# Issuing the transfers of the rows of maxima from ScalarE instead of SyncE in an eight-core attention and expert kernel

**Profile.** How to read it: one execution, slowest core, us unless ns; L and a number is a source line. 1 busy time by engine, 2 the same in 40 slices (tenths; PEclk the granted TensorE clock), 3 DMA queues, 4 the chain that set the end, 5 groups by cost and what they waited for, 6 DMA issues and landing times.

```text
span 1202.9 us, 25355 instructions; the slowest of 8 cores (1168.2 to 1202.9 us)
## 1 busy us (share of the span) xinstructions
PE 932.3 (77%) x9862; PEld 592.9 (49%) x9862; DVE 762.2 (63%) x1539; ACT 564.9 (47%) x881; POOL 284.9 (24%) x484
## 2 busy tenths in 40 slices
PE   3368978797998999964896388999868956963869
PEld 3368974343544554453794012222247933641448
DVE  4744536778777877556544788888357375545744
ACT  2134455365554555632443147777843412422663
POOL 2444561576410100213144000000002311100100
PEclk9689988698999999975897579999978977956989
DMA  7411131221211110140002301100041124103113
GB/s 218 96 32 34 39 91 13 39 29 20 29 19 27 24 21 16 38 123 25 12 30 77 46 11 24 19 15 2 1 125 34 33 64 132 33 1 103 37 53 112
DMA packets 61789, 57.06 MB, mean 47 GB/s; under 512 B 11015, under 2 KB 45928, under 8 KB 61672
## 3 DMA queue, kind: packets, MB, share of 16 engines
q1 hardware_dynamic: 56144, 44.43, 16.3%
q0 software_dynamic: 3584, 7.35, 2.1%
q10 hardware_dynamic: 1944, 3.66, 1.0%
HBM read 33.38 MB, written 11.21 MB: 37 GB/s over the span
## 4 chain that ended last, share of the span: by engine, by line
PE 50%; DVE 26%; issue 6%; ACT 5%; DMA 5%; SPq 4%; POOL 1%; another core or an unknown queue 1%; ACTq 1%; DVEq 1%; POOLq 0%
DVE negmax L2781 13%; PE pO L1766 8%; PE banks L1416 6%; PE pO L1432 6%; PE banks L1709 5%; PE banks L1731 5%; SPq L788 2%; PE pO L1780 2%; PE banks L1689 2%; DMA QS<-max_rows 2%; PE pO L1283 2%; DVE XN L2249 1%; PE banks L1556 1%; PE pO L1569 1%; PE banks L1312 1%
## 5 line engine op out<-in xcount | busy, mean ns | idle before, releaser
L2781 DVE TENSOR_REDUCE negmax<-banks 128x2 f32<-128x1024 f32 (+4 forms) x384 | 397.1, 1065 | 118.4 <-PE banks L1709 65.7
L2137 ACT ACTIVATE XN<-banks 128x1024 f32<-128x1024 f32 x160 | 163.5, 1027 | 97.3 <-PE banks L1689 57.3
L1709 PE MATMUL banks<-KS,QS 48*128 48x512 bf16 x704 | 134.5, 395 | 48.3 <-DVE negmax L2781 21.4
L1731 PE MATMUL banks<-QS,KS 51*128 51x512 bf16 (+3 forms) x768 | 124.0, 354 | 36.3 <-DVE negmax L2781 24.8
L2056 ACT ACTIVATE hidden<-banks,prod 128x256 f32<-128x256 f32 x196 | 79.6, 476 | 117.1 <-PE banks L1416 81.1
L1416 PE MATMUL banks<-XSS,W1S 128*128 x436 | 91.2, 311 | 28.5 <-DVE W1S L2652 11.6
L1709 PEld LDWEIGHTS banks<-KS,QS 48*128 48x128 bf16 x704 | 33.4, 95 | 159.6 <-issue 91.5
L2137 ACT ACTIVATE PT<-banks 128x1024 f32<-128x1024 f32 x80 | 82.0, 1025 | 57.5 <-PE banks L1689 31.3
L2137 ACT ACTIVATE PT_more<-banks 128x1024 f32<-128x1024 f32 x80 | 82.1, 1026 | 50.8 <-PE banks L1689 29.3
L1766 PE MATMUL pO<-XN,VJ 128*32 128x256 f32 (+1 forms) x1472 | 103.6, 361 | 0.4 <-ACT XN L2137 0.3
L1432 PE MATMUL pO<-W_all,hidden 128*128 x784 | 99.6, 283 | 0.2 <-issue 0.2
(11 more groups left out here) (326 smaller groups left out, 1495.8 us busy)
## 6 DMA issues: line engine op xcount, KB each, us to landing
W_all<-in_L_ffn_W_dram SPq DMA_DIRECT2D x48, 256.0 KB, 6.0
WR<-in_L_ffn_W_dram SPq DMA_DIRECT2D x16, 256.0 KB, 3.2
YB<-sorted_dram SPq DMA_DIRECT2D x14, 256.0 KB, 4.7
k_stack_dram<-Kp ACTq DMA_DIRECT2D x12, 272.0 KB, 4.6
KS<-k_stack_dram SPq DMA_DIRECT2D x28, 102.0 KB
KS<-Kp SPq DMA_DIRECT2D x49, 51.0 KB
QS<-Qp SPq DMA_DIRECT2D x50, 48.0 KB
token_dram<-XN SPq DMA_DIRECT2D x8, 256.0 KB, 4.8
```

What stands on the lines that cost most here:

```text
L1709: ins = pe.matmul(o[:, 0:w], Q[:, t * P:(t + 1) * P], K[:, WIN + at:WIN + at + w], start=True, stop=not last, skip_group_check=True)
L1731: ins = pe.matmul(o[:, x:x + count * P], K[:, WIN + kt * P:WIN + (kt + 1) * P], Q[:, q * P:(q + count) * P], start=(x == 0), stop=not caus ...
L2137: act.activation(PT[at % PT_RING], pair.rearrange("p h f -> p (h f)"), ACT.Exp, scale=SCALE).then_inc(exp_done, 1)
L2781: dve.tensor_reduce(dst, src, AX_X, ALU.max, negate=True).then_inc(a_free, 1)
```

**Old kernel.**

- time, median of 3 runs: 1208.14 us
- span of the profiled execution, slowest core (1): 1202.9 us
- spans of the cores: 1168.2 to 1202.9 us
- PE (TensorE matmul) busy: 932.3 us, 77%
- DVE (VectorE) busy: 762.2 us, 63%
- ACT (ScalarE) busy: 564.9 us, 47%
- POOL (GpSimd) busy: 284.9 us, 24%
- chain of waits: PE 50%, DVE 26%, issue 6%, ACT 5%, DMA 5%, SPq 4%, the rest 4%
- on that chain, transfers QS<-max_rows: 2%

**Task.**

```python
# causal
scores = jnp.einsum('bhtd,bhsd->bhts', q, k) * scale
scores = jnp.where(upper[None, None], -jnp.inf, scores)
attn = jax.nn.softmax(scores, axis=-1)
seq_out = jnp.einsum('bhts,bhsd->bhtd', attn, v)
...
# full, used twice
scores = jnp.einsum('bqhd,bkhd->bhqk', q, k) / jnp.sqrt(jnp.float32(dh))
attn = jax.nn.softmax(scores, axis=-1)
ctx = jnp.einsum('bhqk,bkhd->bqhd', attn, v)
...
# window: 32 keys to either side
score = jnp.einsum('bhsd,bhswd->bhsw', q, k_slice) / SCALING
p = jax.nn.softmax(score, axis=-1)
attn = jnp.einsum('bhsw,bhswd->bhsd', p, v_slice)
```

**Patch.** For each "rows" event SyncE waited until the copy was done and issued the two transfers. Now ScalarE makes the copy, waits until it is done and issues the two transfers, ahead of whatever comes next on ScalarE. SyncE keeps its count of them for its wait at the end of a stage. Only for the first job (and, in the full stage, for its first half) does SyncE still wait for the copy before it fills the fourth buffer. The wait of TensorE for the rows (`rows_in`) is as before.

```diff
--- before.py
+++ after.py
@@ -919,16 +919,10 @@
                     fill(j)
                 for what, j, x in mode.schedule():
                     if what == "rows":
-                        m, (first, stop) = mode.split_of(j, x), mode.split_tiles(x)
-                        n.rows[m % 2] += 2
-
-                        sp.wait_ge(rows_ready, n.a + m + 1)
-                        rows = PARTS * (stop - first)
-                        for hh in range(2):
-                            at = STACK * hh + ROWS
-                            sp.dma_start(QS[j % BUFFERS][at:at + PARTS, first * P:stop * P].rearrange("m (t q) -> m t q", q=P),
-                                         max_rows[m % 2][rows * hh:rows * (hh + 1), :]).then_inc(rows_in[m % 2], 16)
+                        n.rows[mode.split_of(j, x) % 2] += 2
                         if j == 0 and x < 2:
+
+                            sp.wait_ge(rows_ready, n.a + mode.split_of(j, x) + 1)
                             fill(BUFFERS - 1)
                     elif what == "scores" and x == mode.H - 1 and j + BUFFERS < mode.jobs:
 
@@ -2146,6 +2140,13 @@
 
                         act.wait_ge(rows_out, n.splits + m + 1)
                         act.activation(max_rows[m % 2][0:rows, :], pair[0:rows, 0].bitcast(BF16)[:, 0:P], ACT.Copy).then_inc(rows_ready, 1)
+
+                        act.wait_ge(rows_ready, n.splits + m + 1)
+                        own = rows // 2
+                        for hh in range(2):
+                            at = STACK * hh + ROWS
+                            act.dma_start(QS[j % BUFFERS][at:at + PARTS, first * P:stop * P].rearrange("m (t q) -> m t q", q=P),
+                                          max_rows[m % 2][own * hh:own * (hh + 1), :]).then_inc(rows_in[m % 2], 16)
                     elif what == "roots":
 
                         act.wait_ge(norm_in, 1)
```

**After the run.** Run time went up by 2.4%.

The kernel takes 1234.3 us (median of 4 runs, 1232.37 to 1240.12) where the kernel before took 1207.93 us beside it: slower, with a ratio of 1.0238 (95% interval 1.0201 to 1.0275), 26 us between the medians. Medians and ratios here leave out slow executions, in which one die runs longer at a lower granted clock; one trace is of such an execution, that of the kernel without the change in the quarter stage, and only lengths on which its two dies agree are taken from it.

What follows compares the result with a forecast made beforehand. Attention was taken as bound by the chain TensorE scores, ScalarE exp, VectorE maxima, TensorE values; 11 + 7 + 3 - 3 = 18 us, less a quarter, left 13 us on 1208: 1221 us, range 1208 to 1232.

Steps and rivals of the forecast that it cites:

- Slower, through ScalarE being held 1.5 us ahead of its exp: At each of 41 copies of rows, two issues hold ScalarE about 1.5 us before its next exp; chance of slower 0.78.
- Causal stage, counted as 0.7 us for each of 16 jobs: Causal stage: late exp brings TensorE to its values about 1.0 us late; counted 0.7 us for 16 jobs, 11 us.
- Quarter and window stages, 0.2 us for each of 16 jobs: Quarter and window stages: ScalarE idles for longer stretches, so only 0.2 us for each of 16 jobs, 3 us.
- Full stage, 1.0 us for each of 7 jobs: Full stage: late exp makes TensorE reach the next job's scores 1.0 us later, for 7 jobs, 7 us.
- The early rows of the full stage: First rows of the full stage: no longer issued behind SyncE's stack copies, which gives 2.9 us back.
- A quarter taken off for slack given back later: Whole kernel: the schedule gives slack back later, so a quarter comes off the 18 us sum, leaving 13 us.

**Why the time came out above the prediction.**

Forecast were 1221 us, with a range of 1208 to 1232; the kernel took 1234.3 us. The main cause of the slower kernel: each of the 41 times that ScalarE copies rows it is then held by two issues of 0.73 us each, ahead of its next exp, which empties a pair of banks that TensorE waits for. The forecast fell short mainly because it put this at 0.2 us for a job in the last stage of attention, where the jobs at an unchanged clock grew by 1.05 us and the end of the stage grew too, and took off 5 us that nothing gave back.

With SyncE issuing all transfers and ScalarE held as long by copies that nobody reads, the kernel took 1.0249 times the time of the kernel before (1.0173 to 1.0325), as against 1.0238 for the change (1.0201 to 1.0275). The causal stage was 282.6 us long in that kernel and 280.7 us with the change, so the transfers' new queue has no part there that could be seen.

The Trainium skill, "DMA: Bandwidth & Descriptors", section "Issuing engines are not separate DMA queues", says that the transfers of all issuing engines run on the same 16 DMA engines, and that issuing from several only saves sequencer time, which "is usually small relative to the DMA itself". The traces show of the first that the packets only changed queue: 1878 of them went from q1 (56144 before, 54266 after) to q10 (1944 and 3822), of 61789 in both. At the last rows of the full stage, TensorE's scores, which waited for the transfers, began 2.72 us behind the start of the issues, for 2.69 before. At the first rows of that stage, issued while SyncE issued stack copies, it was 3.40 us for 2.66. As to the size, here 1.5 us of issuing per pair of transfers was what cost 26 us.

Point by point:

- **Slower, through ScalarE being held 1.5 us ahead of its exp: right.** The issue took 0.73 us on ScalarE's queue, for the 0.74 us seen on SyncE's. The way from the late exp to TensorE was wrong, as the next step says.
- **Causal stage, counted as 0.7 us for each of 16 jobs, 11 us, because the values that read the late exp come 1.0 us late: right in size, by luck in part.** It was 11.6 us, and the kernel took 11 us more with the change in that stage alone. But the exp moved by 1.47 us and TensorE by 1.47 us at the job that the prediction read, and the values that it took for those of the late exp read the exp before it. What TensorE waited for was the pair of banks that the exp empties, an idle of 1.32 us ahead of the next scores. The 0.7 us a job is also a mean of unlike things. On the slowest cores eight of the fifteen stretches between copies of rows had a granted clock of 1.00 both before and after, and grew by 0.07 to 1.19 us, 0.52 us on the mean; by that rate, an estimate, the hold alone makes 8 of the 11.6 us, and the rest goes with a changed clock.
- **Quarter and window stages, 0.2 us for each of 16 jobs, 3 us, on the ground that ScalarE idles longer there: wrong, the step that failed worst.** The quarter stage grew by 6.7 us between its first and last rows, all of it in the last five of its seven distances, and the stretch behind the last rows by 4.1 us, of which 2.7 us lie ahead of the end of the attention: from the last copy of rows to the copy AOT that follows the attention it was 10.65 us on every core before, and with the change 13.4 to 13.6 us on seven cores and 12.4 us on the one whose clock stayed at 1.00. With SyncE issuing in the quarter stage alone, and the change everywhere else, that stage took its old 43.9 us. The window stage grew by 0.8 us. ScalarE's idle time was never read for these stages. Views of busy time in stretches give it (the columns are the stretch, its length, busy time and count of PE, PEld, DVE, ACT and POOL, the granted clock of TensorE as a share, the DMA share and GB/s). Before, in the causal stage and in the second half of the quarter stage, from its fourth copy of rows to its last:

```profile
231.50:500.80 269.30, 241.16 (x3237) 126.91 (x3237) 210.89 (x321) 150.57 (x167) 81.98 (x150) 0.96 0.15 22
...
1124.24:1147.82 23.58, 20.78 (x368) 11.22 (x372) 18.19 (x26) 17.52 (x26) 4.26 (x20) 1.00 0.10 28
```

  ScalarE was busy 56% of the causal stage, 46% of the window stage and 74% of this half of the quarter stage. A quarter job of 6.12 us had 4.4 us of ScalarE's work (72%); with 1.5 us of issuing that makes 5.9 us, and almost no slack is left for the order in which they come. In that order both issues also stand ahead of the copy OT, for which TensorE's gather waits: the gather came 1.05 us later, and the jobs at a clock of 1.00 became 7.17 us long, by the same 1.05 us.
- **Full stage, 1.0 us for each of 7 jobs, 7 us: wrong in size.** The jobs went from about 22.9 to 23.4 us, half of it, and holding ScalarE by unread copies, without the early rows, made the stage 3.0 to 3.8 us longer. The prediction let the late exp hold up the work ahead of the next job's scores. But the values that TensorE computed next read PT_more, which ScalarE had made one exp earlier (the values follow their exp by two chunks), so TensorE went on; only the next max unit waited, 0.51 us, for its banks. The next job's first scores came 3.19 us behind the copy of rows where they came 3.41 us behind it before, not 1.0 us later.
- **The early rows of the full stage, 2.9 us back: right, near its size.** They were issued 2.8 us sooner, TensorE's wait for them ended 2.1 us sooner, and with this part of the change alone the stage was 2.3 us shorter. With the whole change the stage was 1.0 us shorter, about 2 us less than the hold measured by unread copies and this gain add up to. The two first distances between copies of rows in the stage show where that lies: together 34.0 us before, 30.7 with the change, 31.3 with the early rows alone and 35.8 with unread copies. So with the early rows the hold cost nothing there. The other six distances grew from 139.2 to 141.5 us, 2.3 us in place of the 7.
- **A quarter taken off for slack given back later, 5 us: wrong.** With the change in the causal stage only, the stage was 12 us longer and the total 11 us (6 to 16), so what it lost wasn't regained behind it.

The forecast had 11 us for the causal stage, 4 for the full stage with its early rows, 3 for the window and quarter stages and 5 off, 13 us in all. Measured by stage: 11.6 us causal, -1.0 us full, 0.8 us window, 10.8 us in and behind the quarter stage, and 3 us in the stretches between, where the cores scatter as much.

The cost isn't in proportion to the hold. In the causal stage the exp began 0.71 us later with one of the two issues on ScalarE, and the stage grew by 0.6 us; 1.28 us later with shorter copies that nobody reads, and it grew by 5.3 us; 1.47 us later with the change, and it grew by 11.6 us. The same three steps in the quarter stage gave 1.5, 5.2 and 6.7 us. The first step is small because there is slack. Of the last step in the causal stage, 5.4 us on the slowest cores, only 1.8 us stand in the ten stretches of fifteen where TensorE's granted clock was 1.00 in both kernels; 3.7 us stand in the five where it was lower in one or both.

**What to carry to other kernels.**

An issue of a transfer is work of the engine that makes it: price it at its length in the trace, 0.73 us here, and place it in that engine's order as if it were an instruction. Before moving one, read the receiving engine stage by stage and not over the span: ScalarE was busy 47% of the span, and 74% of the half of a stage that lost the most for its length. The busy share alone doesn't rank the stages, though: the full stage had 68% and lost less for its length than the causal stage with 56%. What decides is what stands behind the moved work in that engine's order and who waits for it, here the exp that empties banks and the copy OT. Look up, too, which instruction reads the delayed output, since an engine that works two chunks behind may wait for a buffer and not for the data.

**What the runs showed of the hardware.**

TensorE's granted clock was lower in some stretches with the change. From the third rows of the quarter stage to the end of attention it was 0.96, 1.00 and 1.00 in three stretches before; with the change, two jobs (0.79 and 0.82), the last distance between rows (0.95) and the stretch behind the last rows had less:

```profile
1132.82:1141.03 8.21, 6.59 (x91) 3.25 (x90) 5.17 (x7) 4.32 (x6) 1.01 (x5) 0.79 0.11 30
...
1169.21:1182.73 13.52, 10.14 (x176) 5.65 (x176) 1.12 (x6) 7.96 (x12) 0.29 (x1) 0.87 0.21 60
```

In the first of them the clock was 1.00 up to 1136.0 and 0.50, which is 1.2 of 2.4 GHz, from 1136.5 to 1139.5. Ahead of the fall TensorE had waited 1.06 us for the copy OT, and was busy 0.06 us of the microsecond from 1135.0. There, groups of four matmuls of 51x256 took 0.64 us for 0.39. In a following job TensorE waited 0.84 us at the same place and the clock stayed at 1.00, so no run shows that the idle time alone brings the fall about.

The price of it can be estimated. The job at 1132.82 took 8.21 us and one later, at 0.82, 7.55 us, where those at 1.00 took 7.17: 1.4 us of the 6.5 us that the stage grew on this core. Behind the last rows, the seven cores with a clock of 0.82 to 0.87 took 13.4 to 13.6 us to the end of attention and the one at 1.00 took 12.4.

The very first issue of rows on ScalarE's queue, at 232.65 us, took 1.26 us, where nearly all others took 0.71 to 0.81; no run here shows the reason.
